# Feed forward of a gated cross attention block for two sequences at a time, with the loop written out

## The diff under test

The up projection multiplies each block of weights with the transposed h2 of two sequences, 256 columns at once. Sequence 0 and sequence 15 stay alone; the pairs (1,2), (3,4), ... (13,14) are lots of six pieces, one chunk of 128 hidden features each (the first piece holds chunk 5, with the rest of W1 and W2 in one block). Three pieces run in an even step, three in the next. So step 3 has no feed forward, and the down projection of sequence m runs in step m + 4 (step 2 for sequence 0), with its end in the step after. The loop is written out for all engines. Copies that served the loop's dynamic indices go: the queries are read where they lie and not moved by DMA, the masks and the index of the gather too, and small counting operations on GpSimd. VectorE forms both variances in one operation, adds epsilon in the reduction, and copies no wide score. Four result buffers take the place of one. The order in the last steps is new: the pair (13,14) runs inside the self attention of sequence 15, the down projections of 13 and 14 after it, and those of 12 to 15 in banks of their own.

```diff
-UP_HOME = (2, 0, 1)
+CHUNKS = (5, 0, 1, 2, 3, 4)
+NK = 4
+LAST_LOT = B // 2 - 1
...
-def pipeline(eng, step, last_y=None, last_f=None):
-
-    for n in range(-1, FULL[0]):
+def lot_of(m):
+
+    return 0 if m == 0 else (m + 1) // 2
+
+
+def is_alone(lot):
+
+    return lot in (0, B // 2)
+
+
+def first_piece(lot):
+
+    return 0 if lot == 0 else 6 * lot - 3
+
+
+def place_in_lot(m):
+
+    return 0 if is_alone(lot_of(m)) else (m + 1) % 2
+
+
+class Parts:
+
+
+    def __init__(self, n):
+        self.n = n
+        self.next = 0 <= n + 1 < B
+        self.x = 0 <= n < B
+        self.y = 0 <= n - 1 < B
+        self.f = 0 <= n - 2 < B
+        if n == 2:
+            self.lot, self.pieces = 0, (0, 1, 2)
+        elif 4 <= n < B:
+            self.lot, self.pieces = n // 2 - 1, (0, 1, 2) if n % 2 == 0 else (3, 4, 5)
+        else:
+            self.lot, self.pieces = None, ()
+        self.down = 0 if n == 2 else n - 4 if n >= 5 else None
+        self.out = 0 if n == 3 else n - 5 if n >= 6 else None
+
+
+def pipeline(step, last_y, last_f):
+
+    for n in range(-1, B):
         step(n, n % NS)
-    with eng.Fori(1, 1 + (FULL[1] - FULL[0]) // NS) as it:
-        for j in range(NS):
-            step(NS * it + FULL[0] - NS + j, (FULL[0] + j) % NS, full=True)
-    for n in range(FULL[1], B + 3):
-        if n == B and last_y is not None:
-            last_y(n, n % NS)
-        elif n == B + 1 and last_f is not None:
-            last_f(n, n % NS)
-        else:
-            step(n, n % NS)
-
-
-class Parts:
-
-
-    def __init__(self, n, full):
-        self.n = None if full else n
-        self.next = full or 0 <= n + 1 < B
-        self.x = full or 0 <= n < B
-        self.y = full or 0 <= n - 1 < B
-        self.f = full or 0 <= n - 2 < B
-        self.o = full or 0 <= n - 3 < B
+    last_y(B, B % NS)
+    last_f(B + 1, (B + 1) % NS)
...
-        silu = late[:, 0:DFFP]
-        hidden = late[:, DFFP:2 * DFFP]
-        y_out = late[:, 6 * D:7 * D]
-        kept = [late[:, 7 * D:8 * D], late[:, 8 * D:9 * D]]
-        h2 = late[:, 9 * D:10 * D]
-        x2 = late[:, 10 * D:11 * D]
-        junk = late[:, 11 * D:12 * D]
-        h2_t = late[:, 12 * D:13 * D].rearrange("p (k m) -> p k m", k=KC)
+        homes = [late[:, i * D:(i + 1) * D] for i in range(NTILE)]
+        silu = homes[0:3]
+        hidden_early = [homes[3:6], homes[6:9]]
+        hidden_late = homes[9:12]
+        h2_t = [late[:, i * D:(i + 2) * D].rearrange("p (k e m) -> p k e m", k=KC, e=2) for i in (12, 14)]
+        kept = homes[16:20]
+        h2, x2, junk = homes[20:23]
+
+        def hidden(lot, i):
+            return hidden_early[lot % 2][i] if i < 3 else hidden_late[i - 3]
...
+        def up_bank(lot, i):
+            return sx[(TAIL_BANK if lot >= LAST_LOT else UP_BANK)[i % 3]]
+
+        def tail_sum(m):
+            return sy[(1, 0, 3)[m - (B - 3)]][:, 0:D]
...
-            def step(n, p, full=False):
-                has = Parts(n, full)
-                if has.o:
-                    sp.wait_ge(out_ready, n - 2)
-                    sp.dma_start(out[bass.ds(n - 3, 1), :, :].rearrange("a p d -> (a p) d"), y_out[:, :]).then_inc(out_stored, 16)
-                if has.next:
-                    if not full:
-                        sp.wait_ge(qx_t_ready, n + 2 if n < 1 else B)
-                    at_least(sp, turnedx_ready, n + 1)
-                    sp.dma_start(qx_t[:, :, :], q_all[:, bass.ds(n + 1, 1), :, :].rearrange("p a k m -> p (a k) m")
-                                 ).then_inc(qx_moved, 16)
-
-            pipeline(sp, step)
-            sp.wait_ge(out_stored, 16 * B)
+            for m in range(B):
+                sp.wait_ge(out_ready, m + 1)
+                sp.dma_start(out[m, :, :], kept[m % NK]).then_inc(out_stored[m % 2], 16)
+            for j in range(2):
+                sp.wait_ge(out_stored[j], 16 * B // 2)
...
-                pool.tensor_copy(kv_index[:, :], slot_u[:, bass.ds(b, 1)]).then_inc(kv_index_ready, 1)
-                pool.wait_ge(kv_index_ready, b + 1)
-                at_least(pool, pool_carried, b)
-                pool.tensor_tensor(pool_held[:, :], neg_half[0:1, 0:1], neg_half[0:1, 0:1], ALU.add).then_inc(pool_carried, 1)
                 pool.indirect_dma_start(out=kv_raw[:, :], out_offset=None, in_=kv_sorted,
-                                        in_offset=bass.IndirectOffsetOnAxis(ap=kv_index[:, 0:1], axis=0)
+                                        in_offset=bass.IndirectOffsetOnAxis(ap=slot_u[:, b:b + 1], axis=0)
...
-                    pool.tensor_copy(shut_now[1 - p][:, :, :], shutx[:, bass.ds(n + 2, 1), :, :].rearrange("p a e m -> p (a e) m")
-                                     ).then_inc(shut_copied, 1)
-                    pool.wait_ge(qx_moved, 16 * n + 32)
-                    hold_split()
-                    split(qx_split, qx_t[:, :, :]).then_inc(qx_split_ready, 1)
+                    pool.wait_ge(qx_t_ready, n + 2)
+                    split(qx_split, q_all[:, n + 1, :, :]).then_inc(qx_split_ready, 1)
...
+                bk = up_bank(lot, i)
+                rows = slice(0, P)
+                if i == 0 and is_alone(lot):
+                    act.activation(rest_b[:, 0:P], bk[HALF:P, P:2 * P], ACT.Copy)
+                elif i == 0:
+                    act.activation(rest_b[:, :], bk[HALF:P, 0:2 * P], ACT.Copy)
+                    rows = slice(0, HALF)
+                act.activation(silu[i % 3][rows, :], bk[rows, 0:D], ACT.Tanh, scale=0.5).then_inc(tanh_ready, 1)
...
+                copy_h2(n - 2, three(sx[3]))
                 act.wait_ge(masksy_ready, n)
-                for g in range(2):
+                act.wait_ge(reducedy, G * n - 3)
+                fill(sy[0], shuty_t[:, :], filledy2)
+                act.wait_ge(vy_in_psum, n)
+                act.activation(vy[:, :, 0:HD], sx[2][:, 0:D].rearrange("p (h d) -> p h d", h=H), ACT.Copy).then_inc(vy_ready, 1)
+                for g in range(1, G):
                     act.wait_ge(reducedy, G * n - 3 + g)
                     fill(sy[g], shuty_t[:, :], filledy2)
-                act.wait_ge(vy_in_psum, n)
-                act.activation(vy[:, :, 0:HD], sx[2][:, 0:D].rearrange("p (h d) -> p h d", h=H), ACT.Copy).then_inc(vy_ready, 1)
-                for g in range(2, G):
-                    act.wait_ge(reducedy, G * n - 3 + g)
-                    fill(sy[g], shuty_t[:, :], filledy2)
-                tanh(1, n - 2)
+                tanh(LAST_LOT, 0)
                 act.wait_ge(maxy_in_psum, n)
                 act.activation(maxy_t[:, :, :], turned_max(sx[2]), ACT.Copy).then_inc(maxy_t_ready, 1)
+                tanh(LAST_LOT, 1)
                 act.wait_ge(turnedy_ready, n)
                 exponentials(probsy, sy, Y_EXPS, probsy_ready)
-                tanh(2, n - 2)
-
-            pipeline(act, step, last_y)
+                for i in range(2, 6):
+                    tanh(LAST_LOT, i)
+
+            def last_f(n, p):
+                copy_h2(n - 2, three(sx[2]))
+                for i in range(3):
+                    tanh(LAST_LOT + 1, i)
...
-            def ff_up(i, m):
-
-                bk, n = up_bank(i, m), 2 * UP_HOME[i]
-                if i == 0:
-                    parts = ((w1_pad, n), (w1_pad, n + 1), (w2_pad, n))
+            def ff_up(lot, i):
+
+                bk, moving = up_bank(lot, i), h2_t[lot % 2]
+                if is_alone(lot):
+                    width, c = P, (2 * i + 4) % 6
+                    parts = ((w1_pad, c), (w1_pad, c + 1), (w2_pad, c), (w2_pad, c + 1))[0:3 if i == 0 else 4]
                 else:
-                    parts = ((w1_pad, n), (w1_pad, n + 1), (w2_pad, n), (w2_pad, n + 1))
+                    width, c = 2 * P, CHUNKS[i]
+                    parts = ((w1_pad, c), (w2_pad, c))[0:1 if i == 0 else 2]
                 for j, (w, c) in enumerate(parts):
                     for k in range(KC):
-                        ins = pe.matmul(bk[:, j * P:(j + 1) * P], w[:, k, c * P:(c + 1) * P], h2_t[:, k, :],
+                        act_t = moving[:, k, 0, :] if is_alone(lot) else moving[:, k, :, :].rearrange("p e m -> p (e m)")
+                        ins = pe.matmul(bk[:, j * width:(j + 1) * width], w[:, k, c * P:(c + 1) * P], act_t,
                                         start=(j + k == 0), stop=(k == KC - 1), skip_group_check=True)
                 ins.then_inc(up_ready, 1)
 
-            def ff_down(i, m):
-                pe.wait_ge(hidden_ready, 3 * m + i + 1)
+            def ff_down(m, i, dst):
+
+                lot = lot_of(m)
                 for j in range(2):
-                    n = 2 * UP_HOME[i] + j
-                    rows = slice(0, P if n < FC - 1 else HALF)
-                    ins = pe.matmul(sy[1][:, 0:D], hidden[rows, n * P:(n + 1) * P], w3_pad[rows, n, :],
+                    if is_alone(lot):
+                        piece, c, place = i, (2 * i + 4) % 6 + j, j
+                    else:
```

(222 more changed lines are left out.)

136 lines of the change are left out of this document (49 added, 87 removed).

## The computation

```python
x = x + tanh(g_xattn) * xattn(layernorm(x), ctx, ...)
x = x + tanh(g_ffn) * block(layernorm(x), ...)

def xattn(query, key, value, ...):
    Q = query @ Wq
    K, V = key @ Wk_b[bucket of the row], value @ Wv_b[bucket of the row]
    scores = Q K^T / 4, open where query_time < key_time
    return softmax(scores) V @ Wo + bo

def block(x, ...):
    idx = top_k(x @ w_router, 128)
    h = rmsnorm(x[idx], g1)
    q, k, v = h @ W_qkv.T
    x_attn = softmax(q k^T / 4, causal) v @ W_out.T
    h2 = rmsnorm(x[idx] + x_attn, g2)
    x_ff = silu(h2 @ W1.T) * (h2 @ W2.T) @ W3.T
    return x[idx] + x_attn + x_ff
```

## Baseline

| | before |
|---|---|
| runs, us | 477.67, 472.68, 477.10 (median 477.10) |
| profiled execution: own time, span | 478.88, 477.1 |
| TensorE busy in the span | 432.7 us (91%), 4128 records |
| VectorE busy | 349.5 us (73%) |
| ScalarE busy | 278.7 us (58%) |
| GpSimd busy | 179.6 us (38%) |
| 301 to 349 us (steady steps): TensorE, VectorE, ScalarE busy of 48.00 us | 47.42, 40.88, 33.20; granted clock 1.00 |
| 421 to 445 us: the same of 24.00 us | 20.25, 16.57, 10.74; granted clock 1.00 |
| 445 to 477 us: the same of 32.00 us | 25.59, 13.82, 8.53; granted clock 0.95 |
| one product with a mask (128 x 512, bf16) | 0.39 us |

### Its profile

The page is one execution under the profiler, slowest core; times in us unless marked ns, Lnnn a source line. Parts: engine busy times, 40 slices in busy tenths (PEclk is TensorE's granted clock), DMA queues, the critical chain, the costliest instruction groups (busy, mean ns, idle before and its releaser), DMA issues.

```text
span 477.1 us, 11794 instructions
## 1 busy us (share of the span) xinstructions
PE 432.7 (91%) x4128; PEld 321.7 (67%) x4128; DVE 349.5 (73%) x1002; ACT 278.7 (58%) x588; POOL 179.6 (38%) x392
## 2 busy tenths in 40 slices
PE   0399998987799999999999999999999999999687
PEld 0144447774577877778787777777877778777556
DVE  6429760466787979797979797978979797987542
ACT  1034443445576767767776767776777767763331
POOL 4477663143533424242433333434434242220200
PEclk9999999999999999999999999999999999999998
DMA  8389946101001010100000000101010100000000
GB/s 308 112 278 381 315 161 210 34 3 33 23 12 42 7 45 7 39 22 22 22 22 22 22 22 22 33 11 33 11 44 3 41 22 22 0 13 12 1 12 12
DMA packets 16528, 29.31 MB, mean 61 GB/s; under 512 B 3054, under 2 KB 10392, under 8 KB 16248
## 3 DMA queue, kind: packets, MB, share of 16 engines
q1 hardware_dynamic: 12968, 21.51, 12.8%
q0 software_dynamic: 2384, 7.21, 5.4%
q10 hardware_dynamic: 1152, 0.28, 0.3%
HBM read 18.76 MB, written 8.13 MB: 56 GB/s over the span
## 4 chain that ended last, share of the span: by engine, by line
PE 68%; DVE 14%; issue 9%; DMA 3%; ACT 3%; POOL 2%; POOLq 0%; DVEq 0%
PE bank L824 13%; PE bank L865 12%; PE bank L874 10%; PE bank L782 9%; PE bank L803 7%; PE bank L844 4%; PE bank L852 3%; PE bank L816 2%; PE bank L770 2%; PE bank L830 2%; PE bank L837 2%; DVE mixed_blocks L1197 2%; DVE maxy_pad L1189 2%; DVE maxy_pad L1183 2%; DMA kv_raw<-kv_sorted,kv_index 1%
## 5 line engine op out<-in xcount | busy, mean ns | idle before, releaser
L641 ACT ACTIVATE bank<-shut_now 128x512 f32<-128x512 bf16 x112 | 65.7, 600 | 55.0 <-DVE maxx_pad L1183 36.3
L865 PEld LDWEIGHTS bank<-tile_ctx,w_pad 128*128 128x128 f32 x704 | 83.9, 195 | 11.9 <-issue 7.0
L865 PE MATMUL bank<-tile_ctx,w_pad 128*128 128x128 f32 x704 | 90.8, 283 | 0.5 <-ACT tile_ctx L667 0.5
L1183 DVE TENSOR_REDUCE maxy_pad<-bank 128x4 f32<-128x512 f32 x64 | 40.6, 678 | 26.9 <-PE bank L824 26.9
L1183 DVE TENSOR_REDUCE maxx_pad<-bank 128x4 f32<-128x512 f32 x64 | 41.0, 686 | 20.8 <-PE bank L824 20.6
L874 PE MATMUL bank<-w_pad,tile_ctx 128*128 128x256 f32 x192 | 55.3, 404 | 0.0
L527 POOL TENSOR_TENSOR powy_out<-powy_in,neg_half 128x2 f32<-128x2 f32 x16 | 11.5, 720 | 92.1 <-DVE powy_in L1253 92.1
L782 PE MATMUL bank<-wkv_sb,tile_ctx_t 128*128 x92 | 45.7, 622 | 0.3 <-issue 0.3
L874 PEld LDWEIGHTS bank<-w_pad,tile_ctx 128*128 128x128 f32 x192 | 32.4, 188 | 16.2 <-issue 13.6
L641 ACT ACTIVATE bank<-shuty_t 128x512 f32<-128x512 bf16 x64 | 38.0, 598 | 6.8 <-DVE maxy_pad L1183 4.6
L636 ACT ACTIVATE probsy<-bank 128x512 f32<-128x512 f32 x64 | 33.1, 602 | 7.3 <-PE bank L837 7.3
(11 more groups left out here) (198 smaller groups left out, 904.7 us busy)
## 6 DMA issues: line engine op xcount, KB each, us to landing
wkv_sb<-in_wkv SPq DMA_DIRECT2D x1, 4096.0 KB, 13.5
kv_sorted<-probsx SPq DMA_DIRECT2D x12, 256.0 KB, 6.7
kv_sorted<-probsy SPq DMA_DIRECT2D x11, 256.0 KB, 5.4
x_all<-in_x SPq DMA_DIRECT2D x4, 512.0 KB, 8.5
qx_t<-wkv_sb SPq DMA_DIRECT2D x16, 128.0 KB, 2.0
out<-tile_ctx SPq DMA_DIRECT2D x16, 128.0 KB, 1.7
time_rows<-in_times SPq DMA_DIRECT2D x1, 1024.0 KB, 5.8
wqkv_sb<-in_wqkv_t SPq DMA_DIRECT2D x1, 768.0 KB, 8.9
```

The source lines that it names most:

```text
L641: act.activation(bk[:, :].rearrange("p (c m) -> p c m", c=C), mask.unsqueeze(1).to_broadcast([P, C, P]), ACT.Copy, scale=NEG).then_inc(don ...
L865: ins = pe.matmul(bk[:, j * P:(j + 1) * P], w[:, k, c * P:(c + 1) * P], h2_t[:, k, :], start=(j + k == 0), stop=(k == KC - 1), skip_group_ ...
L1183: ins = dve.tensor_reduce(pad[:, :, g, 0], side[g][:, :].rearrange("p (c m) -> p c m", c=C), AX.X, ALU.max)
```

## On the chip

The edit saved 0.9% of the run time.

The changed kernel takes 472.45 us (median of 19 executions, 468.33 to 473.53), the kernel before beside it 476.94 us (19 executions, 471.44 to 479.28): ratio 0.991, 95% interval 0.988 to 0.994. It is faster, by 0.9% and not by the 2% forecast; the time lies inside the forecast range (460 to 473.5), at its slow end.

A forecast was written before the change was run, and what follows sets the result against it. TensorE was taken to set the pace in the steady part, busy for 98.8% of a 22.35 us step. The terms summed as 477 - 3 - 4.5 - 2.5 - 1.5 + 2 = 467.5 us, range 460 to 473.5.

The forecast's parts named there:

- steady steps: Eleven full steps: pairing, fewer small VectorE operations and no loop branch save 0.25 us each, 3 us in all.
- step 3, without feed forward: TensorE's work falls to 15 us, but maxima, exponentials and divisions keep the step at about 18: a gain of 4.5 us.
- step 4: This step has no down projection, so it gains 2.5 us.
- first steps: Query copy, counters and index copy leave GpSimd's and the queues' way: 1 to 2 us gained, 1.5 in the sum.
- end: Last steps get back some 10 us of work; holes of about 7 us and faster last records leave 2 us added.
- width: Up projections at 256 columns take 9.6 us for two sequences, against about 5.1 for one: 0.3 us a step at best.
- a loss that the forecast named as a possibility: Even steps: first piece has 4 records, not the 12 covering exponentials; part of the saving goes to ScalarE and VectorE waits.
- The step that failed: Work leaving steps 3 and 4 was to save 4.5 and 2.5 us, about what TensorE is spared until other engines' waits show.
- strongest way to slower: Waits of 0.4 us in twelve steps, nothing from steps 3 and 4, end 10 us longer: about 484 us; slower by over 1%: 0.06.

## Looking back

### Why the forecast of 467.5 us missed the size of the gain

The forecast was: the paired kernel takes 477 - 3 (steady steps) - 4.5 (step 3, without feed forward) - 2.5 (step 4) - 1.5 (first steps) + 2 (end) = 467.5 us. Measured were 472.45 us against 476.94, a gain of 4.5 us and not of 9.5. Between the two profiled executions the difference is 6.4 us: 3.6 less ahead of step 1, 1.6 more in step 1, 0.5 less in step 2, 1.9 and 1.0 less in steps 3 and 4, 1.2 more in step 5, 4.2 less in steps 6 to 15, 2.1 more in the end. The profiled execution before took 478.88 us, 1.9 above its median.

**The main cause of the measured gain is the clean-up, not the pairs.** With the loop written out, the copies and counters gone from GpSimd and DMA, and VectorE's chains shortened, but the feed forward still one sequence at a time and the old order at the end, the kernel takes 470.75 us against 475.42 of the kernel before on the same chip (ratio 0.990, 0.987 to 0.993). With pairs, deferral and the new end on top it took 472.88 us against 475.83 on another chip (0.993, 0.989 to 0.996): nothing is added, though these two intervals overlap. What pairs, deferral and new end do shows at full clock, on one chip: 465.67 to 466.59 us without them, with TensorE's waits filled by idle products, and 469.04 to 469.59 with them, in the four of ten executions at granted clock 1.00. Without them the kernel is 3.3 us faster by the medians. From the start of step 1 to the end the traces at full clock say the same: 362.6 us without, 366.2 with.

**The steady steps: a gain as forecast, larger, and from other sources.** The forecast took 0.25 us off each of eleven steady steps: at best 0.3 from width, part of that lost to waits, and something for small operations of VectorE and the loop's branch. The steps went from 22.40 us (22.31 and 22.49 in turn) to 22.01 with pairs and 21.90 without. Writing out the loop alone gave 0.11 us of it (22.29) and 1.4 us in all (475.42 to 473.98, ratio 0.997). In the rest, TensorE no longer waits for VectorE's maxima (2.5 us in nine waits before, 1.5 with the loop written out, none after) and goes on sooner behind VectorE's score, which is no longer copied wide. Which of the removed operations on VectorE and GpSimd did how much of this was not tried apart. Counted over the eleven steps 5 to 15 the profiles differ by 3.0 us, just the forecast's 3. That is luck: steps 6 to 15 gain 4.2, and step 5 loses 1.2, for which the forecast had no term.

**Width: the forecast put it at 0.3 us a step at best, part of it lost to waits; it gave 0.06.** The up projections of two sequences take 10.26 us with 256 columns, 10.42 before. With pairs kept and 128 columns used, a pair of steps takes 44.14 instead of 44.02 us: 0.12. A record of 256 columns costs 0.218 us and one of 128 0.111, twice 0.111 less 0.218 is 0.004 us. The Trainium skill, "TensorE: Matmul & The Clock Gate", section "Back-to-back issue gap", gives N / 2.4 + 2.5 ns for the gap of an isolated product of N columns at full clock. An estimate from it, which takes each float32 record for two such products, is that one record of 256 columns instead of two of 128 saves 5 ns; the trace agrees with its 4. Against the saving stands a loss that the forecast named as a possibility: in an even step, whose first piece is only 4 records, TensorE starts the second piece 0.18 us later than with one sequence at a time, and turns the maxima another 0.09 later. Pairs take 0.11 us a step more than one sequence at a time.

**The step that failed: what an emptied step saves.** The forecast took 4.5 us off step 3 and 2.5 off step 4, 7 together. Against the kernel before they saved 1.9 and 1.0, and step 5, which the forecast left alone, took 1.2 us longer: 1.8 in all. Two things are behind it.

*The work comes back as waits.* The forecast let the chain of maxima, exponentials and divisions keep step 3 at 18 us, and let step 4 shrink by all the work taken out. Even at full clock step 3 takes 19.0 us, step 4 21.2, and step 5 23.65: together 3.4 us under the kernel before, and 1.8 under the same kernel without pairs. TensorE had covered that chain with the feed forward; in step 3 it waits 1.3 us for the divided values and 1.4 for the normalised rows, and step 5, which has its full work again, still starts with waits of 0.75 us for VectorE's maxima and 0.36 for the normalised h2. Some 10.5 us of products (one up and two down projections) left the steps before the last self attention, by the forecast's own count. Yet the kernel without pairs, which keeps them there, takes only 0.9 us longer from the start of step 1 to that point, both at full clock (328.2 us against 327.3).

*The clock falls, which the forecast did not think of in the middle of the kernel.* Behind waits like those the granted clock is 0.50 for about 3.3 us (0.72 on average over six) in step 1 and again in step 3: 1.6 us more for each (21.92 against 20.37, and 20.57 against 19.02). This was shown from both sides. Eight more mask products in each of these two steps, put where TensorE waits, bring the clock to 1.00 in all four executions and the time to 468.63 us (ratio 0.986, 0.984 to 0.989). And the unaltered kernel, in ten executions on one chip, takes 469.0 to 469.6 us in the four that happen to keep the clock, 472.8 to 473.8 in the others. In the first 19 executions, 6 kept it. The Trainium skill says on the same page, section "What's actually happening", that "the default state is throttled, and activity releases the throttle", and that the number of slow products at the start of one kernel differs from run to run. The falls behind waits, the return in full work and the 10 of 29 executions that kept the clock agree with this, here in the middle of a kernel.

In step 1 the clean-up brings this about: the fall is there in the kernel without pairs too (21.97 us), and neither in the profile before nor in the one with only the loop written out (20.33 and 20.34). At full clock the step is no shorter than before (20.37), but TensorE's two longest waits in it are 1.8 and 1.4 us instead of 1.2 and 1.2. That the longer waits are the reason is likely, as filling them brings the clock back; which removed operation made them longer was not tried.

**The end: the right size, in part by luck.** Forecast were 2 us more; measured are 2.1 (36.81 to 38.88). The holes were filled, and the last 44 records took 5.2 us instead of 6.8 behind a busy engine, both as forecast. But this compares an end that loses time to the clock (0.50 from 465 to 468 us) with one that doesn't. Without its one fall the old end would have taken 35.2 us, an estimate (36.81 - 1.6), and the new one 3.7 more. In the kernel with the clean-up alone the old end has two such falls and takes 37.66 us; with its waits filled by twelve mask products it has none and takes 34.41, the new one 38.9. So the moved work costs 4.5 us there, and what the new order saves of the clock, twelve idle products save as well.

**The first steps: the forecast's 1.5 us were not found.** It put them down to the query copy, counters and index copy leaving GpSimd and the queues. Steps 1 and 2 together take 43.7 us at full clock against 44.2 before, 0.5 less, and 45.3 with the fall in step 1. Step 1 began 3.6 us earlier than in the profile before. But the kernel before with only its loop written out, whose first stage and first steps are the same, also begins step 1 at 100.4 us. So the 105.0 of the profile before was a late start of its kind and no gain of the change that these runs show. Some 1.5 us of it are a fall of the clock, an estimate from the same products in both traces (3.78 us from start to start against 2.25): there the granted clock is 0.50 from 83 to 86 us, behind waits of 1.33 and 0.56 us, and the other profiles have none at that point.

Two figures of the forecast do not follow from its own terms. Step 3 without 5.1 and 2.7 us of feed forward and with 1.3 us of masks is 15.9 us of TensorE's work and not 15. And its strongest way to slower adds up to 487 us or more (467.5 and 0.4 for each of twelve steps, 7 for steps 3 and 4, 8 for the end), not 484. Neither changes the forecast time.

### What to carry to other kernels

A step that is freed of work on the bounding engine gets shorter only down to the chain of the other engines, and the next full step may pay back a part; before counting moved work as saved, add up that chain. Where TensorE is left waiting in a kernel that otherwise keeps it busy, look at the granted clock behind the wait, and try idle products into a free bank there: here they took 3.2 us off the changed kernel, two falls of the clock, and cost the path nothing that could be measured. And when a change bundles a new scheme with a clean-up, run the clean-up alone: here it was all of the gain that was measured.

### What the runs showed of the hardware

- The granted clock fell to 0.50 behind waits of 1.8 and 1.4 us in step 1 and of 1.3 and 1.4 us in step 3, in the middle of a kernel at full clock, and not in every execution of the same program: 4 of 10 and 6 of 19 kept 1.00. A fall of 3.3 us cost 1.6 us; one of 6.8 us, in step 1 of the kernel with 128 columns, cost 2.1, as TensorE was waiting in part of it. The kernel before never kept the clock in 27 executions on two chips (0.986 to 0.996).
- The step at a pass end of the hardware loop was 0.18 us longer than the other (22.49 and 22.31 us); written out, each of these steps took 22.29. The step behind the loop took 22.35 us, and 21.90 with the loop written out.
- Four 128 x 512 mask products take 0.97 us at full clock and 1.82 at half, start to start.
